# Top layers of a CIN recommender: groups 4 and 5 as two units of their own, and all blocks of a pair in one step

**Profiler page.** How to read it: one execution, slowest core, us unless ns; L and a number is a source line. 1 busy time by engine, 2 the same in 40 slices (tenths; PEclk the granted TensorE clock), 3 DMA queues, 4 the chain that set the end, 5 groups by cost and what they waited for, 6 DMA issues and landing times.

```text
span 454.0 us, 6859 instructions
## 1 busy us (share of the span) xinstructions
PE 417.9 (92%) x2416; PEld 278.9 (61%) x2416; DVE 325.2 (72%) x524; ACT 226.7 (50%) x439; POOL 303.7 (67%) x324
## 2 busy tenths in 40 slices
PE   4348788899979999999999999999999999999997
PEld 1124445566646666766667666766666666666796
DVE  2576877888787778788878878788778886488400
ACT  1325545555554555455565556554555565455423
POOL 5777777777777777777777777777777777740000
PEclk9758998999999999999999999999999999999999
DMA  7221222200000000000000000000000000000000
GB/s 202 66 49 33 55 59 54 53 8 7 8 7 9 6 8 6 8 7 9 7 8 8 6 8 8 8 6 8 7 8 8 9 6 8 7 6 1 1 1 2
DMA packets 17804, 8.90 MB, mean 20 GB/s; under 512 B 6565, under 2 KB 16938, under 8 KB 17770
## 3 DMA queue, kind: packets, MB, share of 16 engines
q0 software_dynamic: 10240, 2.58, 6.4%
q1 hardware_dynamic: 7530, 5.88, 4.6%
HBM read 8.43 MB, written 0.00 MB: 19 GB/s over the span
## 4 chain that ended last, share of the span: by engine, by line
POOL 62%; issue 20%; PE 15%; DMA 1%; ACT 1%; DVE 0%; POOLq 0%
POOL emb L324 62%; PE l_ps L412 4%; PE x_ps L366 2%; PE prod_ps L396 2%; PE x_ps L361 1%; PE z_ps L438 1%; PE l_ps L438 1%; PE x_ps L363 1%; PE x_ps L362 1%; PE z_ps L338 1%; PE z_ps L433 1%; DMA emb<-in_tables,rows_at 0%; PE x_ps L373 0%; DMA idx<-in_ids 0%; PE prod_ps L382 0%
## 5 line engine op out<-in xcount | busy, mean ns | idle before, releaser
L324 POOL DMA_INDIRECT emb<-in_tables,rows_at x320 | 303.5, 948 | 99.9 <-issue 97.2
L692 DVE TENSOR_TENSOR z_ps<-z_ps,first 128x512 f32<-128x512 f32 x160 | 108.7, 698 | 62.9 <-PE z_ps L338 57.1
L704 DVE TENSOR_TENSOR low<-z_ps,high 128x512 fp32r<-128x512 f32 x128 | 88.1, 688 | 10.1 <-ACT high L559 7.1
L559 ACT CAST high<-z_ps 128x512 fp32r<-128x512 f32 x128 | 74.9, 588 | 37.3 <-DVE z_ps L692 37.0
L412 PEld LDWEIGHTS l_ps<-prod,w_sb 128*128 128x128 f32 x624 | 76.3, 191 | 22.3 <-issue 22.0
L412 PE MATMUL l_ps<-prod,w_sb 128*128 128x128 f32 x624 | 84.8, 282 | 0.0
L366 PE MATMUL x_ps<-products,ws_a 128*128 128x512 f32 x128 | 65.7, 596 | 0.0
L361 PE MATMUL x_ps<-high,ws_h 128*128 128x512 f32 x128 | 61.8, 483 | 0.0
L396 PE MATMUL prod_ps<-xb,x1t 64*128 64x160 f32 x512 | 52.6, 325 | 6.6 <-ACT prod L580 4.6
L338 PE MATMUL z_ps<-x,select 64*128 64x512 bf16 (+1 forms) x224 | 50.4, 391 | 6.0 <-DVE small L699 4.1
L580 ACT COPY prod<-prod_ps 128x640 f32<-128x640 f32 x64 | 44.4, 693 | 16.4 <-PE prod_ps L396 16.0
(11 more groups left out here) (61 smaller groups left out, 377.4 us busy)
## 6 DMA issues: line engine op xcount, KB each, us to landing
emb<-in_tables,rows_at POOLq DMA_INDIRECT x320, 2.3
w_sb<-in_w SPq DMA_DIRECT2D x3, 640.0 KB, 4.7
weights<-in_wt SPq DMA_DIRECT2D x2, 512.0 KB
w_sb<-in_w SPq DMA_DIRECT2D x1, 576.0 KB, 4.3
select_f<-in_select SPq DMA_DIRECT2D x1, 512.0 KB, 3.5
ws_a<-in_w0a SPq DMA_DIRECT2D x1, 448.0 KB, 4.7
ws_b<-in_w0b SPq DMA_DIRECT2D x1, 448.0 KB, 6.7
dense_f<-in_dense SPq DMA_DIRECT2D x1, 384.0 KB, 7.2
```

The source lines that it names most:

```text
L324: pool.indirect_dma_start(emb[0:rows, s % EMBS, j, :], None, tables, bass.IndirectOffsetOnAxis(ap=rows_at[0:rows, s, j:j + 1].bitcast(U32) ...
L559: nc.scalar.copy(by_batch(high[:, i % len(SPLIT), :]), product(c)).then_inc(split_high, 1)
L692: nc.vector.tensor_tensor(to, product(c), by_batch(first[:, s % 2, :]), ALU.mult).then_inc(made, 1)
L704: nc.vector.tensor_tensor(by_batch(low[:, i % len(SPLIT), :]), product(c), by_batch(high[:, i % len(SPLIT), :]), ALU.subtract).then_inc(sp ...
```

**Timings so far.**

| | value |
|---|---|
| time, median of 3 | 457.47 us (456.6 to 457.5) |
| profiled execution | 455.83 us, span 454.0 us |
| TensorE matmuls (PE) | 417.9 us busy, 92% of the span |
| VectorE (DVE) | 325.2 us, 72% |
| GpSimd (POOL) | 303.7 us, 67% |
| ScalarE (ACT) | 226.7 us, 50% |
| granted TensorE clock, mean | 0.974 of full speed |

**Computes.**

```python
e = jnp.stack([tbl_f[ids[:, f]] for f in range(39)], axis=1)      # 1024 x 39 x 16, written as 39 lookups
# _cin, with X0 = Xi = e, for W0 (39*39 x 128) and W1 (39*128 x 128)
z = jnp.einsum('bmd,bnd->bdmn', X0, Xi).reshape(B, D, M0 * mi)
Xi = jnp.einsum('bdp,po->bod', z, W)
# both layers concatenated, summed over d: 1024 x 256
h = jnp.concatenate([z, dense_ctx], axis=1)
h = jnp.maximum(h @ W_top1 + b_top1, 0.0)                         # 272 -> 512
h = jnp.maximum(h @ W_top2 + b_top2, 0.0)                         # 512 -> 256
y = h @ W_top3                                                    # 256 -> 1
```

**Change tried.** The second pair of groups (2, 3) has all seven of its blocks in step 20, where it had four there and three in step 24. Groups 4 and 5, one unit with seven blocks in step 28 before, are two units of 128 samples each, with seven blocks in step 24 and seven in step 28. Their bank is cut to 128 columns, and the wait that keeps the outputs of an earlier group from being overwritten follows the new units. The units after the last step keep their place and are renumbered.

```diff
-TOPS = [((0, 1), {12: 4, 16: 3}), ((2, 3), {20: 4, 24: 3}), ((4, 5), {28: 7}), ((6,), {}), ((7,), {})]
+TOPS = [((0, 1), {12: 4, 16: 3}), ((2, 3), {20: 7}), ((4,), {24: 7}), ((5,), {28: 7}), ((6,), {}), ((7,), {})]
 TOP_FILLS = {4: (0, 1, 3, 5), 3: (0, 1, 3), 7: range(7)}
...
         def top_bank(u, i):
 
-            return l2_ps[:, 2 * GB:4 * GB] if TOPS[u][1] else z_ps[(MLP * u + i) % 2][:, 0:GB]
+            return l2_ps[:, 2 * GB:(2 + len(TOPS[u][0])) * GB] if TOPS[u][1] else z_ps[(MLP * u + i) % 2][:, 0:GB]
+
+        def unit_of(g):
+
+            return [g in groups for groups, _ in TOPS].index(True)
...
-            top_layers(3, 0)
+            top_layers(4, 0)
...
             for i in range(MLP):
-                top_layers(4, i)
+                top_layers(5, i)
...
             def copy_outs(g):
                 at = slice(g % 2 * GB, (g % 2 + 1) * GB)
-                if g in (2, 4, 6):
-                    act.wait_ge(mlp_done, MLP * (g // 2 - 1) + MLP1)
+                if g >= 2:
+                    act.wait_ge(mlp_done, MLP * unit_of(g - 2) + MLP1)
```

More of the change, by code:

```diff
@@ L508, in _ @@
             end = STEPS - 1
-            top_layers(3, 0)
+            top_layers(4, 0)
             turn_x1(end)
-            top_layers(3, 1)
+            top_layers(4, 1)
             multiply_layers(end, 0)
-            top_layers(3, 2)
+            top_layers(4, 2)
             multiply_layers(end, 1)
-            top_layers(3, 3)
+            top_layers(4, 3)
             layer2(GROUPS - 1, 0, 13)
-            top_layers(3, 4)
+            top_layers(4, 4)
             layer2(GROUPS - 1, 13, 26)
-            top_layers(3, 5)
+            top_layers(4, 5)
             layer2(GROUPS - 1, 26, NF)
-            top_layers(3, 6)
+            top_layers(4, 6)
             for i in range(MLP):
-                top_layers(4, i)
+                top_layers(5, i)
         @block.scalar
@@ L648, in _ @@
             end = STEPS - 1
-            end_top(3, 0)
+            end_top(4, 0)
             copy_x1t(end)
-            end_top(3, 1)
+            end_top(4, 1)
             copy_prod(end, 0)
-            end_top(3, 2)
+            end_top(4, 2)
             copy_prod(end, 1)
             for i in range(3, MLP - 1):
-                end_top(3, i)
+                end_top(4, i)
             copy_outs(GROUPS - 1)
-            end_top(3, MLP - 1)
+            end_top(4, MLP - 1)
             for i in range(MLP):
-                end_top(4, i)
+                end_top(5, i)
         @block.vector
```

**Estimate beforehand.** TensorE was taken to bound the kernel where the change acts, gathers close behind. Steps 20 to 30 summed to 54.6 + 50.1 + 38.0 = 142.7 us against 142.61, the rest untouched: 457.7 us, range 456.6 to 459.0.

**After the run.** The kernel now needs 0.66% more time.

The changed kernel took 460.09 us (median of 5 runs, 459.48 to 461.18), the kernel before 456.84 us in the same comparison (5 runs, 456.6 to 457.5). The ratio is 1.0066 with a 95% interval of 1.005 to 1.0083: slower by 3.25 us.

The account below looks back on a forecast made before the run.

Parts of the forecast that it names:

- TensorE and the gathers are balanced in steps 20 to 27, so little can be won: Steps 20 to 27: ten gathers pace a step at about 12.5 us, TensorE needs about 12.13, so it hardly idles.
- Step 20 will look like the step 28 of before, 54.6 us for four steps: Steps 20 to 23: 30.36 + 2 x 12.13 = 54.6 us with seven pair blocks in step 20, 4.7 more than before.
- The gathers run ahead, their three buffers allow it: During the heavier steps 20 to 23, GpSimd's gathers continue ahead of TensorE, using three buffers; no size given.
- A single unit costs TensorE 4.6 us against 8.75 for a pair: Units of steps 24 and 28: second-layer block 0.89 us, first-layer about 0.55; two singles add 0.45 us of matmuls.
- 0.2 us of idling in each of the two steps: Steps 24 and 28: short blocks cover evictions between TensorE's pieces less well, allowed 0.2 us of idling each.
- Step 24 takes 12.2 and step 25 13.65 us: Step 24 about 12.2 us, step 25 12.13 + 1.5 = 13.65, giving 50.1 us for steps 24 to 27.
- The rival that the forecast named: Steps 24 and 28: TensorE waits 0.7 us each for ScalarE's evictions, kernel about 458.8 us; slower had chance 0.27.

**Why the prediction was wrong.**

The forecast was 457.7 us with a range up to 459.0 and "practically no change"; the kernel took 460.09 us, slower by 0.66% (interval 0.5 to 0.83%).

**The main cause.** The change gives step 20 three more blocks of a pair, and TensorE pays for them in full: steps 20 to 23 went from 49.93 to 54.58 us, 4.65 more. The steps that became lighter do not give that back. Before the change, step 24 held three pair blocks, long enough to keep TensorE busy through every wait of the step, and it took 13.63 us. Its rows in the kernel before (the first pick, second-layer blocks, transposes, a multiplication and picks, then the next step's first pick; start us, us) have no idle time:

```profile
321.32 0.38 PE L333 MATMUL z_ps<-x,select 128*128 128x512 bf16 x1 [0.24 <-DVE x L678]
...
325.39 1.89 PE L438 MATMUL l_ps<-h,weights 128*128 128x256 f32 x8
327.12 0.60 PE L373 MATMUL x_ps<-eye,x 128*128 128x128 f32 x4
...
327.97 1.99 PE L438 MATMUL l_ps<-h,weights 128*128 128x256 f32 x8
329.89 0.81 PE L396 MATMUL prod_ps<-xb,x1t 64*128 64x160 f32 x8
330.54 0.38 PE L338 MATMUL z_ps<-x,select 64*128 64x512 bf16 x2
...
334.95 0.39 PE L333 MATMUL z_ps<-x,select 128*128 128x512 bf16 x1
```

(The 0.24 us in the first row lie before the step, and from the multiplication to the picks it is 0.65 us, the distance without a gap.) Emptied of them, with all else as before, it took 11.47 us, only 2.16 us less: TensorE stands about 2.4 us waiting for ScalarE's copies and VectorE's results (an estimate from the distances of its rows' starts), and 1.8 us of matmuls without use put into those waits left the step at 11.48 us. No wait for a gather shows in that step. With the pair moved alone, steps 24 to 27 gave back 2.31 us (50.19 to 47.88) and steps 28 to 30 another 0.26, so steps 20 to 30 grew by 4.65 - 2.31 - 0.26 = 2.1 us, and that kernel took 459.53 us (457.26 for the kernel before in the same comparison). The tail behind the stretch is 40.0 us long in this kernel, in the changed one and in the one before, within 0.1.

**What the split of groups 4 and 5 did.** Nothing, on balance. Against the kernel with the pair moved alone, steps 24 and 25 grew by 3.23 us (11.47 + 12.12 to 13.07 + 13.75) and steps 28 and 29 shrank by 3.29 us (15.09 + 15.01 to 13.07 + 13.74). Group 4 takes up most of the 2.4 us in step 24 that were empty, but two single units cost more than one pair, and step 28 in turn is left with 0.6 us unused. The whole stretch took 144.62 us with the split and 144.68 without it.

**Point by point:**

- *TensorE and the gathers are balanced in steps 20 to 27, so little can be won*: right as far as it goes. The steps without top-layer blocks (22, 23, 26 and 27) took 12.12 to 12.15 us after the change. Before it, steps 20, 23 and 27 took 12.20, 12.45 and 12.29 us; what they have above 12.14, 0.5 us in all, was all that faster gathers could have won there.
- *Step 20 will look like the step 28 of before, 54.6 us for four steps*: right, 54.58 us.
- *The gathers run ahead, their three buffers allow it*: right. From 260 to 420 us, ScalarE waited for a gather 2 times for 1.5 us, where it had waited 9 times for 6.7 us.
- *A single unit costs TensorE 4.6 us against 8.75 for a pair*: this step failed. The four first-layer blocks of a unit, taken from the trace in which TensorE has no gap there, take 0.64, 0.73, 0.58 and 0.74 us from start to next start, 2.69 us and not 4 x 0.55 = 2.2. The 0.55 us was one distance in the tail of the kernel before (446.06 to 446.61 us), where block follows block; the next two there are 0.70 and 0.58. That a block costs more between other kinds of matmuls is likely, but no run tests it. The miss is 0.49 us in each of steps 24 and 28.
- *0.2 us of idling in each of the two steps*: the second step that failed. The gaps are about 0.58 us. Adding 1.11 us of matmuls without use early in the step lengthened it by 0.49 us, adding 0.44 us, half in each of two gaps of 0.28 and 0.27 us, left it at 13.07 us, and adding 1.11 us late cost 1.11.
- *Step 24 takes 12.2 and step 25 13.65 us*: 13.07 and 13.75. The misses of 0.49 and 0.38 us add up to those 0.87 us of step 24, and the 0.1 us of step 25 comes on top. Two such pairs of steps make 1.9 us, the error of the stretch (144.62 against 142.7). The rival that the forecast named, short blocks that leave TensorE waiting by 0.7 us in each of the two steps, was nearly right in this term; the forecast itself took 0.2.
- *The range*: it ended at 459.0 us. With the true 2.0 us on the 457.47 us from which the forecast started, the sum would have been 459.5, above the range. On the 456.84 us that the kernel before took in the comparison it would have been 458.9, just inside. The measured 460.09 us holds another 1.2 us, which is not explained (below).

**How the profile can mislead here.** Over step 24 of the changed kernel (327.80 to 340.80 us) the table by stretches counts TensorE busy for nearly all of the time, at the full clock; columns are the stretch, its length, busy time of each engine, then the granted clock.

```profile
327.80:340.80 13.00, 12.78 (x78) 8.84 (x77) 10.09 (x17) 7.96 (x17) 9.71 (x11) 1.00 0.08 7
```

Yet two more matmuls, 0.44 us, went into that step for nothing. Two neighbouring rows show how, first of the changed kernel, then of the same kernel with five idle matmuls early in the step, where TensorE comes late and has no gap:

```profile
331.90 0.66 PE L437 MATMUL l_ps<-outs,weights 128*128 128x128 f32 x4
332.68 0.66 PE L377 MATMUL x_ps<-eye,x 128*128 128x128 f32 x4
```

```profile
331.64 0.66 PE L440 MATMUL l_ps<-outs,weights 128*128 128x128 f32 x4
332.14 0.60 PE L377 MATMUL x_ps<-eye,x 128*128 128x128 f32 x4
```

The Trainium skill, "Perfetto Trace Analysis", section "Tensor Engine Instruction (MATMUL, LD_WEIGHTS)", says that the profiler estimates the end of a matmul from its size and a delay rather than observing it. The trace agrees: where TensorE has no gap, the four matmuls at 331.64 us run by their row to 332.30, 0.16 us past the next start at 332.14. With the gap, the row at 331.90 ends at 332.56, 0.12 us ahead of the next start at 332.68, and the profile names no wait. So a gap of 0.28 us shows as 0.12. What decides is the distance of starts in a step that has a wait against one that has none.

**What stays open.** The stretch explains 2.0 us, and the first comparison measured 3.25, with an interval of 2.3 to 3.8 us. For the five other changed kernels, measured in two later comparisons, the medians agree better with the stretch of their trace: 2.3 us slower for the pair moved alone (2.1 by its trace), 2.8 with five early idle matmuls (3.0), 4.0 with the five placed late (4.6), 2.0 for the change with two idle matmuls (1.8), and 2.2 for the pair moved with eight idle matmuls (2.3). That speaks against a steady cost outside the stretch.

Against it stands that both traces of the kernel before reach step 20 at 271.4 to 271.5 us and all six of changed ones at 272.4 to 275.7. In all but one of the eight the difference lies ahead of the first pick of step 0, in the first ten gathers: from that pick to step 20 they take 250.9 to 251.5 us, and the pick comes at 19.9 and 20.2 us in the kernel before and at 20.9 to 22.2 in the others. The instructions up to there are the same. But both traces of the kernel before were of executions 1 us or more under the median. No run separates chance from an effect of the changed program on its start, so about 1.2 us of the 3.25 is unexplained.

**What to carry to other kernels.**

In this kernel, filler work on TensorE was free only up to the waits that it covered, and only ahead of them: the same 1.1 us of matmuls cost 0.5 us early in a step and 1.1 us late. Before moving filler from a step, ask what the step takes without it; if the rest of the loop has a floor (here 11.47 us, of which TensorE needs about 9, by the estimate above), an emptied step gives back less than the fuller one costs. Take the price of a block from several rows, and from a place where it stands between the same neighbours, and read gaps in TensorE's work from distances of starts, not from its busy time.

**What the runs showed of the hardware.**

- An fp32 matmul of 128x128 by 128 columns, repeated five times in a row at the full clock, cost 0.22 us each (1.11 us in step 24, 1.12 in step 28).
- The stretch up to step 20 varies by microseconds though its instructions are unchanged: the first pick of step 20 came at 271.39 and 271.46 us in the traces of the kernel before and at 275.69 us in the changed kernel with two idle matmuls, whose added work lies in steps 24 and 28. In that trace steps 4 and 5 took 15.48 and 14.78 us instead of 11.83 and 12.14, and the mean granted clock from 60 to 90 us was 0.84, a mixture of its two levels of 1.2 and 2.4 GHz. The row of the table by stretches:

```profile
60.00:90.00 30.00, 23.65 (x104) 13.16 (x104) 21.80 (x36) 13.51 (x25) 22.69 (x25) 0.84 0.21 49
```

The same row of the kernel before, with a clock of 0.94 and 122 recorded matmuls instead of 104:

```profile
60.00:90.00 30.00, 25.04 (x122) 14.68 (x120) 23.17 (x37) 15.18 (x28) 22.69 (x25) 0.94 0.19 42
```

- Single gathers took longer in the first 20 us, while the constants and the first layer's weights are loaded. In the changed kernel three stand out against the usual 0.94 us (the last row is the tenth gather, the end of step 0's):

```profile
9.93 1.68 POOL L328 DMA_INDIRECT emb<-in_tables,rows_at  x1 [0.30 <-issue]
11.92 1.79 POOL L328 DMA_INDIRECT emb<-in_tables,rows_at  x1 [0.30 <-issue]
14.01 1.85 POOL L328 DMA_INDIRECT emb<-in_tables,rows_at  x1 [0.30 <-issue]
...
17.42 0.92 POOL L328 DMA_INDIRECT emb<-in_tables,rows_at  x1 [0.30 <-issue]
```

In the same place of the kernel before the longest was 1.43 us, and the tenth came 1.97 us earlier:

```profile
12.47 1.43 POOL L324 DMA_INDIRECT emb<-in_tables,rows_at  x1 [0.30 <-issue]
...
15.45 0.92 POOL L324 DMA_INDIRECT emb<-in_tables,rows_at  x1 [0.30 <-issue]
```

The first pick of step 0 followed the end of the tenth gather by 3.83 us in the kernel before and by 3.82 in the changed one, so these gathers are the whole of its 1.96 us of delay. Why they took longer, no run shows.
